# Key distances moved behind the next sample's projections in a token-mixing, attention and expert kernel

## The chip, the cores and the metric

The kernel runs on one core of a Trainium2 chip. The core has TensorE (PE, matrix products into eight PSUM banks), VectorE (DVE), ScalarE (ACT), GpSimd (POOL) and SyncE (SP, which issues the transfers). Each runs its own list of instructions in order, and they wait for each other through semaphores. The metric is the device time of one execution in microseconds (us).

## The reference

32 samples go through three layers. Cut to what matters here:

```python
def tok(x, ...):                      # x: 32 x 64 x 256 x 4
    q, k, v = proj(Wq), proj(Wk), proj(Wv)          # 256 x 256 per sample
    ew, ek = exp(w_bias * local_mask), exp(k)
    num, den = ew @ (ek * v), ew @ ek
    y = sigmoid(q) * num / den
    return layernorm(y @ out_w + out_b + flatten(x)) * ln_g + ln_b

def attn(h, ...):                     # 384 tokens, 16 heads of 16
    Q, K, V = h @ Wq.T + bq, h @ Wk.T + bk, h @ Wv.T + bv
    landmarks = K[:, :, landmark_idx, :]
    C_Q, C_K = sq_dists(Q, landmarks), sq_dists(K, landmarks)   # max(|x|^2 + |l|^2 - 2 x.l, 0)
    Phi_Q, Phi_K = exp(-C_Q / temperature), exp(-C_K / temperature)
    W = exp(-C_K[:, :, landmark_idx, :] / temperature) + REG * eye
    Y, n = solve(W, Phi_K.T @ V), solve(W, sum(Phi_K))
    return (Phi_Q @ Y) / max(Phi_Q @ n, 1e-10) @ Wo.T + bo

h = concatenate([tok(x), txt])        # 256 + 128 tokens of 256
h = h + attn(layernorm(h))
h = h + ffn(layernorm(h))             # two layers with routed low-rank experts
```

## The kernel before

The landmark indices name few distinct tokens, so the program for 16 slots runs; in it CH, the number of head groups, is 2. It has two phases over the 32 samples. The systems phase (`systems_phase`, L431, to about 845 us) does the first layer, the projections and distances of the attention, and the small linear systems; the output phase does the rest. The change touches the systems phase alone.

There a software pipeline (`pipeline`, L86) runs on each engine. In turn t each stage works on sample t - skew. TensorE's list is `order` (L483): a stage, its index and its skew; what stands in it is run from left to right in every turn:

- "kv" and "q" (L631, L646, skew 2): key, value and query projections of the first layer, into banks 0, 1 and 2
- "den" and "num" (L662): the products with exp(w_bias), "den" after ScalarE's exponentials `ek` (L785), "num" after VectorE's products of exponentials and values (L953, `opening`)
- "cq" (L729 to L732, skew 5): the query distances, banks 3 and 4
- "t", "xt", "z": turns of the key kernels, of the normalised rows XN, and right sides
- "ak", "aq": attention's key and query projections; "h" (L681): the first layer's output; "v" (skew 4): attention's values, banks 0, 1 and 2
- "ck" (L729 to L732, skew 4, the last of the turn): the key distances, banks 3 and 4, from keys KT, squares KS and the landmark matrices LL. GpSimd makes LL (`landmarks`, L925) once the low halves of the keys are there.

A bank may be written again when its last user has freed it (`Ring.wait`, L126). Which banks a stage uses is `own` (L492 to L495). "v" leaves banks 0 to 2 to ScalarE, which frees each with its copy `take_v` (L843). ScalarE's order in a turn ends with the takes of "ak" and "aq" (L831 to L834), `split_x` (XS L775 and XO L778, for the sample two turns ahead) and `take_v`. `split_x` waits for the "h" of two samples back (L774), which is the "h" of the same turn. On VectorE the turn begins with the steps of the inverse deviation (`dev`, small instructions, lines 381 to 397, with one step of a linear solver before every second of them from sample 14 on). Between them stand the norms of the landmarks (L1045) and the clamps (L1065) of "ck", then `opening`. After the last step come `denominator` (L962), the clamps of "cq", and the rest. The normalised rows XN (L807) need the last step of `dev`, and "xt" on TensorE needs XN. The key kernels (L853) need the clamps of "ck".

Of the kernel before, what the change touches and what calls it, by code (L numbers as in the profile page):

```python
# [19 lines left out]
NT = 3  # L20
# [410 lines left out]
def systems_phase(nc, ins, t, slots, spill, solver=None):  # L431
# [4 lines left out]
    CH = HA // hpc  # L436
# [8 lines left out]
    with ExitStack() as ctx, nc.Block() as block:  # L445
# [3 lines left out]
        def sem(name):  # L449
# [30 lines left out]
        Z = sb("z", [P, 2, CH, R])  # L480
        W = sb("w", [P, 2, CH, slots])

        order = ([("kv", 0, 2), ("kv", 1, 2), ("q", 0, 2), ("den", 0, 2), ("num", 0, 2)]  # L483
                 + [("cq", i, 5) for i in range(CH)] + [("t", i, 5) for i in range(NT * TB)]
                 + [("xt", 0, 4), ("xt", 1, 4)] + [("z", i, 5) for i in range(ZB)]
                 + [("ak", 0, 4), ("ak", 1, 4), ("aq", 0, 4), ("aq", 1, 4), ("h", 0, 2)]
                 + [("v", i, 4) for i in range(NT)] + [("ck", i, 4) for i in range(CH)])
        per = {stage: sum(1 for job in order if job[0] == stage) for stage, _, _ in order}
        ready = {s: Signal(sem("ready_" + s), n) for s, n in per.items()}
        free = {s: Signal(sem("free_" + s), n) for s, n in per.items()}  # L490
# [456 lines left out]
        def _(ve):  # L947
            def v_exp_k(i):
                def step(x):
                    ve.wait_ge(ek_made.sem, ek_made.upto(x, i))  # L950
                    if x.follows(2):
                        ve.wait_ge(ready["num"].sem, ready["num"].upto(x, back=2))
                    ve.tensor_tensor(EK[:, x.par, i, 1, :], EK[:, x.par, i, 0, :], ring.bank("kv", i)[:, M:2 * M],  # L953
                                     ALU.mult).then_inc(free["kv"].sem, 1)
                return step
# [39 lines left out]
            def deviation(n):  # L995
                def step(x):
                    if n == 0:
                        if not (isinstance(x.s, int) and x.s == N):
                            ve.wait_ge(stat1.sem, stat1.upto(x))
                        if x.follows(1):  # L1000
                            ve.wait_ge(stat2.sem, stat2.upto(x, back=1))
                        if x.follows(1):
                            ve.wait_ge(free["h"].sem, free["h"].upto(x, back=1))
                        if x.follows(2):
                            ve.wait_ge(xn_made.sem, xn_made.upto(x, back=2))
                    if solver and n % 2 and x.s >= 14:
                        solver.advance(1, ve, 0)
                    inverse_deviation(ve, x, ST, RS, rs_made, n)
                return step
# [32 lines left out]
            def landmark_norm(i):  # L1042
                def step(x):
                    ve.wait_ge(ready["ck"].sem, ready["ck"].upto(x, i))
                    ve.tensor_tensor_reduce(LD[:, i, :], ring.bank("ck", i)[:, T:TL], t.diag[:, :], 1.0, 0.0,  # L1045
                                            ALU.mult, ALU.add, LN[:, i:i + 1]).then_inc(ln_made.sem, 1)
                return step

            def clamp(stage, i):
                width = TL if stage == "ck" else T  # L1050

                def step(x):
                    if stage == "cq":
                        ve.wait_ge(ready[stage].sem, ready[stage].upto(x, i))
                    else:
                        ve.wait_ge(ln_made.sem, ln_made.upto(x, i))
                    if i >= 2:
                        made = pk_made if stage == "ck" else pq_made
                        ve.wait_ge(made.sem, made.upto(x, i - 2))
                    elif stage == "ck":  # L1060
                        if x.follows(1):
                            ve.wait_ge(pq_made.sem, pq_made.upto(x, CH - 2 + i, back=1))
                    else:
                        ve.wait_ge(pk_made.sem, pk_made.upto(x, CH - 2 + i))
                    ve.tensor_scalar(CK[:, i % 2, 0:width], ring.bank(stage, i)[:, 0:width], LN[:, i:i + 1], 0.0,  # L1065
                                     ALU.subtract, ALU.max).then_inc(free[stage].sem, 1)
                return step
# [43 lines left out]
            dev = [(2, deviation(n), 1) for n in range(rows + 1)] + [(3, deviation(n), 1) for n in range(rows + 1, rows + 12)]  # L1111
            norms = [(5 if CH == 2 else 4, landmark_norm(i)) for i in range(CH)]
            clamps = [(5 if CH == 2 else 4, clamp("ck", i)) for i in range(CH)]
            rest = [(5, right_sides(i, part)) for i in range(ZB) for part in range(4)]
            opening = [(2, v_exp_k(0)), (2, v_exp_k(1))]
            if CH == 2:
                head = [dev[6]] + norms + [dev[7], clamps[0], dev[8], clamps[1], dev[9], opening[0], dev[10], opening[1]]
                tail = []
            else:
                head = opening + dev[6:11]  # L1120
                tail = [step for i in range(CH) for step in (norms[i], clamps[i])]
# [715 lines left out]
def computation(nc, ins, out, banks, marks, semaphore, slots):  # L1837
# [3 lines left out]
    with ExitStack() as ctx:  # L1841
# [31 lines left out]
        with ExitStack() as scope:  # L1873
            t.systems = systems_tensors(nc, scope, slots)
            landmark_tables(nc, ins, slots, t)
            systems_phase(nc, ins, t, slots, spill, solver)
# [89 lines left out]
```

## Time and profile before

| | us |
|---|---|
| median of the runs | 1752.45 (1750.6 to 1753.89) |
| the profiled execution | 1750.11 |
| its span in the trace | 1748.3 |
| TensorE busy in the span | 1627.8 (93%) |
| VectorE busy | 1383.3 (79%) |
| ScalarE busy | 837.3 (48%) |
| GpSimd busy | 427.8 (24%) |

The span is the stretch from the first to the last instruction; about 1.8 us of the execution lie around it. Weight loads (PEld) overlap the matrix products (PE). Matmuls are pipelined, so one starts before the one ahead of it has ended, and their ends are modelled; starts are the safer measure of how fast they follow each other. An "idle" time in a row is what the engine stood before that instruction, with the engine and line that released it.

### The profile page before, as it was taken

To read this page: it belongs to the slowest core of one execution; us is meant where nothing else is said; L and a number is where in the kernel's file an instruction comes from. 1 tells how busy PE (TensorE), PEld (TensorE's weight loads), DVE (VectorE), ACT (ScalarE), POOL (GpSimd) and SP (SyncE) were. 2 spreads that over 40 slices of the span, in tenths; PEclk is the share of its full clock that TensorE was granted. 3 is DMA by queue.
4 is the path that set the end of the run, shared out by engine and by line. 5 is a ranking of instruction groups with operands and counts; after the bars stand their busy time and mean duration, and the time that the engine had idled before them with its cause. 6 is when DMAs were issued, how large, how long until landed. Compare 5 with 4: busy or idle time off the path is not lost. (4 is left out here: it accounts for less than half of the span.)

```text
span 1748.3 us, 34876 instructions
## 1 busy us (share of the span) xinstructions
PE 1627.8 (93%) x11116; PEld 1584.2 (91%) x11116; DVE 1383.3 (79%) x4362; ACT 837.3 (48%) x1680; POOL 427.8 (24%) x534
## 2 busy tenths in 40 slices
PE   1599999999999999998599999999999999999997
PEld 1499999999999999998499999999999999999997
DVE  2588888888888988887678888889888887677673
ACT  1467667766667676666233323333333333333331
POOL 1344444443443444343200101101011010010100
PEclk9999999999999999999799999999999999999999
DMA  4211122221222221201200111101111011010110
GB/s 120 82 58 53 55 68 68 71 68 44 61 68 71 68 62 43 86 26 57 66 29 29 56 40 52 55 28 55 53 33 55 28 55 58 28 55 32 51 37 20
DMA packets 73659, 93.67 MB, mean 54 GB/s; under 512 B 32318, under 2 KB 51712, under 8 KB 73568
## 3 DMA queue, kind: packets, MB, share of 16 engines
q1 hardware_dynamic: 71616, 91.05, 17.1%
q10 hardware_dynamic: 1952, 1.66, 0.4%
q8 instruction: 26, 0.43, 0.1%
q14 instruction: 65, 0.53, 0.1%
HBM read 53.30 MB, written 39.39 MB: 53 GB/s over the span
## 5 line engine op out<-in xcount | busy, mean ns | idle before, releaser
L406 PE MATMUL bank<-w,b_hid 128*128 128x284 f32 x2304 | 324.2, 297 | 0.2 <-DVE b_hid L1714 0.2
L406 PE MATMUL bank<-b_xt,w 128*128 128x384 f32 x1536 | 318.6, 343 | 0.0
L406 PEld LDWEIGHTS bank<-w,b_hid 128*128 128x128 f32 x2304 | 309.0, 189 | 0.6 <-DVE b_hid L1714 0.4
L406 PEld LDWEIGHTS bank<-b_xt,w 128*128 128x128 f32 x1536 | 269.0, 190 | 0.0
L1635 ACT ACTIVATE b_hid<-bank 128x384 fp32r<-128x384 f32 x256 | 126.0, 492 | 260.8 <-PE bank L1570 260.8
L1669 POOL TENSOR_TENSOR b_yy<-b_yl,bz 128x272 f32<-128x272 f32 x32 | 23.2, 725 | 683.0 <-DMA b_yl<-y_spill 683.0
L1714 DVE SCALAR_TENSOR_TENSOR b_hid<-bank,b_hid 128x384 fp32r<-128x384 f32 x256 | 142.1, 555 | 23.4 <-ACT b_hid L1635 22.1
L915 POOL TENSOR_TENSOR a_ks<-a_kw,a_ks 128x400 fp32r<-128x400 f32 x64 | 102.7, 1605 | 166.8 <-ACT a_ks L834 166.8
L662 PE MATMUL bank<-a_ew,a_ek 128*128 128x256 f32 x512 | 118.9, 386 | 15.8 <-ACT a_ek L785 15.8
L1065 DVE TENSOR_SCALAR a_ck<-bank,a_ln 128x384 f32<-128x384 f32 (+1 forms) x128 | 79.0, 622 | 58.5 <-PE bank L732 58.5
L662 PEld LDWEIGHTS bank<-a_ew,a_ek 128*128 128x128 f32 x512 | 96.8, 194 | 29.1 <-ACT a_ek L785 16.5
L969 DVE RECIPROCAL a_de<-a_de 128x256 f32<-128x256 f32 x64 | 107.4, 1719 | 0.1
L889 POOL TENSOR_TENSOR a_h<-a_h,a_ln_g 128x256 f32<-128x256 f32 x64 | 45.7, 737 | 234.3 <-ACT a_h L799 234.3
L1653 ACT ACTIVATE b_e<-b_d 128x9 f32<-128x9 f32 x64 | 13.2, 206 | 174.4 <-DVE b_d L1780 165.0
L1570 PE MATMUL bank<-b_zt,lora_b 96*128 96x384 f32 x256 | 86.7, 339 | 0.1
L406 PE MATMUL bank<-wo,b_ot 128*128 128x256 f32 x576 | 80.5, 286 | 1.2 <-DVE b_ot L1724 1.2
L406 PE MATMUL bank<-a_xt,a_attn_wk 128*128 128x400 f32 x384 | 78.3, 352 | 1.2 <-DVE a_xt L1020 1.2
L406 PE MATMUL bank<-a_attn_wv,a_xt 128*128 128x256 f32 x576 | 79.1, 291 | 0.0
L775 ACT ACTIVATE a_xs<-a_x 128x1024 fp32r<-128x1024 f32 x32 | 66.8, 2088 | 25.5 <-PE bank L681 17.7
L406 PEld LDWEIGHTS bank<-wo,b_ot 128*128 128x128 f32 x576 | 76.2, 193 | 1.6 <-DVE b_ot L1724 1.6
L631 PE MATMUL bank<-a_wkv_hi,a_xs 128*128 128x128 f32 x256 | 59.5, 275 | 19.4 <-DVE a_xs L1025 19.3
L1677 POOL TENSOR_TENSOR b_h<-b_h,bo 128x768 f32<-128x768 f32 x32 | 59.2, 1850 | 66.1 <-DMA b_h<-h_spill 55.9
(214 smaller groups left out, 3909.0 us busy)
## 6 DMA issues: line engine op xcount, KB each, us to landing
a_x<-in_x SPq DMA_DIRECT2D x64, 256.0 KB, 3.9
h_spill<-a_h SPq DMA_DIRECT2D x32, 384.0 KB, 4.2
pq_spill<-a_pq SPq DMA_DIRECT2D x32, 384.0 KB, 4.1
b_pq<-pq_spill SPq DMA_DIRECT2D x32, 384.0 KB, 3.4
b_h<-h_spill SPq DMA_DIRECT2D x32, 384.0 KB, 3.8
out<-b_out SPq DMA_DIRECT2D x32, 384.0 KB, 2.5
a_h<-in_txt SPq DMA_DIRECT2D x32, 128.0 KB, 2.1
a_pk<-in_w SPq DMA_DIRECT2D x1, 568.0 KB, 3.7
```

Source lines behind the costliest of these rows:

```text
L406: mm = pe.matmul(out, a, b, start=start and n == 0, stop=stop and n == len(passes) - 1)
L631: pe.matmul(o[:, :, h * C:(h + 1) * C], XS[:, x.par, h, i * P:(i + 1) * P], wkv_hi[:, :].rearrange("p (a n) -> p a n", a=2), start=(h == 0 ...
L662: mm = pe.matmul(ring.bank(stage)[:, hp * L:(hp + 1) * L], EK[:, x.par, sc, which, hp * P:(hp + 1) * P], ew[:, sc, :], start=(sc == 0), st ...
L775: act.activation(XS[:, x.par, :, :], X[:, x.par, :, :].rearrange("p l h -> p h l"), ACT.Copy)\
L889: po.tensor_tensor(H[:, x.par, i, :], H0[:, i, :], ln_g[:, :], ALU.mult).then_inc(hg_made.sem, 1)
L915: po.tensor_tensor(square[:, 1, i, :], whole[:, i, :], square[:, 0, i, :], ALU.subtract)\
L969: ve.reciprocal(DE[:, i, :], DE[:, i, :]).then_inc(de_made.sem, 1)
L1065: ve.tensor_scalar(CK[:, i % 2, 0:width], ring.bank(stage, i)[:, 0:width], LN[:, i:i + 1], 0.0, ALU.subtract, ALU.max).then_inc(free[stage ...
L1570: pe.matmul(ring.bank("hid", i)[:, 0:T], lo_b[:, own], ZT[0][:, :], start=False, stop=True)\
L1635: act.activation(HID[:, x.par, 0, i, :], ring.bank("hid", i)[:, 0:T], ACT.Relu)\
L1677: po.tensor_tensor(H[:, x.par, :, :], H[:, x.par, :, :], bo[:, :].unsqueeze(1).broadcast_to([P, NT, M]), ALU.add).then_inc(hb_made.sem, 1)
L1714: ve.scalar_tensor_tensor(out=HID[:, x.par, 1, i, :], in0=ring.bank("hid", i)[:, 0:T], scalar=0.0, in1=HID[:, x.par, 0, i, :], op0=ALU.max ...
```

## The change

The key distances "ck" get skew 5 and stand behind "q", ahead of "den", in the program of 16 slots (CH is 2). So those of a sample are made in the next turn, behind the "kv" and "q" of the sample three further on. VectorE's head of the turn does `opening` first, then the norms and the clamps of "ck". The program for more slots keeps its order.

```diff
-        order = ([("kv", 0, 2), ("kv", 1, 2), ("q", 0, 2), ("den", 0, 2), ("num", 0, 2)]
+        late = [("ck", i, 5 if CH == 2 else 4) for i in range(CH)]
+        order = ([("kv", 0, 2), ("kv", 1, 2), ("q", 0, 2)] + late * (CH == 2) + [("den", 0, 2), ("num", 0, 2)]
...
-                 + [("v", i, 4) for i in range(NT)] + [("ck", i, 4) for i in range(CH)])
+                 + [("v", i, 4) for i in range(NT)] + late * (CH != 2))
...
-                head = [dev[6]] + norms + [dev[7], clamps[0], dev[8], clamps[1], dev[9], opening[0], dev[10], opening[1]]
+                head = [dev[6], opening[0], dev[7], opening[1], dev[8]] + norms + [dev[9], clamps[0], dev[10], clamps[1]]
```

TensorE, before, at the end of a turn of the loop and the start of the next: `a_attn_wv` is "v", `a_kt` and `a_ks` are "ck", `a_wkv` is "kv". In brackets are the semaphores that an instruction waits for.

```order
541 L406 MATMUL bank<-a_attn_wv,a_xt 128x256 [waits a_free_ak]
542 L406 MATMUL bank<-a_attn_wv,a_xt 128x256 x5
543 L726 ISA [waits a_free_ak]
544 L406 MATMUL bank<-a_kt,a_ll 128x400 [waits a_free_aq,a_ll_made]
545 L406 MATMUL bank<-a_kt,a_ll 128x400 x2
546 L731 MATMUL bank<-a_ks,a_bd 128x400 [waits a_ks_low]
547 L732 MATMUL bank<-a_ks,a_bd 128x400
548 L406 MATMUL bank<-a_kt,a_ll 128x400 [waits a_free_aq,a_ll_made,a_free_ak]
549 L406 MATMUL bank<-a_kt,a_ll 128x400 x2
...
554 L631 MATMUL bank<-a_wkv_hi,a_xs 128x2x64 [waits a_free_v,a_xo_made,a_xs_low]
555 L634 MATMUL bank<-a_wkv_lo,a_xo 128x2x64
```

And TensorE at the same place of the changed program (`a_wq` is "q", `a_ew,a_ek` is "den"):

```order
541 L406 MATMUL bank<-a_attn_wv,a_xt 128x256 [waits a_free_ak]
542 L406 MATMUL bank<-a_attn_wv,a_xt 128x256 x5
...
545 L632 MATMUL bank<-a_wkv_hi,a_xs 128x2x64 [waits a_free_v,a_xo_made,a_xs_low]
546 L635 MATMUL bank<-a_wkv_lo,a_xo 128x2x64
...
561 L647 MATMUL bank<-a_xs,a_wq_hi 128x256 [waits a_free_v]
...
568 L649 MATMUL bank<-a_xo,a_wq_lo 128x256
569 L406 MATMUL bank<-a_kt,a_ll 128x400 [waits a_free_aq,a_ll_made,a_free_ak]
570 L406 MATMUL bank<-a_kt,a_ll 128x400 x2
...
577 L663 MATMUL bank<-a_ew,a_ek 128x256 [waits a_free_z,a_ek_made]
```

"kv", which waits for the banks of "v", now follows "v" directly; "ck" stands between "q" and "den", and is a turn later.

VectorE, before, in the head of a turn (L1045 norms, L1065 clamps, L953 products of exponentials and values, L1190 and L1194 the solver, the rest deviation steps):

```order
788 L1045 ISA a_ld,a_ln<-bank,diag 128x16
...
792 L1190 TENSOR_TENSOR v_pr<-v_a,v_row 128x24x9
793 L393 TENSOR_TENSOR a_rs<-a_rs 128x5
794 L1065 TENSOR_SCALAR a_ck<-bank,a_ln 128x400
795 L395 SCALAR_TENSOR_TENSOR a_rs<-a_rs 128x5
796 L1065 TENSOR_SCALAR a_ck<-bank,a_ln 128x400
797 L1194 TENSOR_REDUCE v_rd<-v_pr 128x24
798 L397 SCALAR_TENSOR_TENSOR a_rs<-a_rs 128x5
799 L953 TENSOR_TENSOR a_ek<-a_ek,bank 128x256
800 L393 TENSOR_TENSOR a_rs<-a_rs 128x5
801 L953 TENSOR_TENSOR a_ek<-a_ek,bank 128x256
```

And VectorE at the same place of the changed program:

```order
788 L954 TENSOR_TENSOR a_ek<-a_ek,bank 128x256
789 L1191 TENSOR_TENSOR v_pr<-v_a,v_row 128x24x9
790 L393 TENSOR_TENSOR a_rs<-a_rs 128x5
791 L954 TENSOR_TENSOR a_ek<-a_ek,bank 128x256
792 L395 SCALAR_TENSOR_TENSOR a_rs<-a_rs 128x5
793 L1046 ISA a_ld,a_ln<-bank,diag 128x16
...
797 L1195 TENSOR_REDUCE v_rd<-v_pr 128x24
798 L397 SCALAR_TENSOR_TENSOR a_rs<-a_rs 128x5
799 L1066 TENSOR_SCALAR a_ck<-bank,a_ln 128x400
800 L393 TENSOR_TENSOR a_rs<-a_rs 128x5
801 L1066 TENSOR_SCALAR a_ck<-bank,a_ln 128x400
```

The two products of exponentials have moved ahead of the norms and the clamps. The number of deviation steps behind the last of the four is the same; two more of them stand ahead of the first clamp.

## Rows read from the trace of the kernel before

**Rows 1.** The page, part 1: busy time, share of the span, instructions of each engine.

```profile
PE 1627.8 (93%) x11116; PEld 1584.2 (91%) x11116; DVE 1383.3 (79%) x4362; ACT 837.3 (48%) x1680; POOL 427.8 (24%) x534
```

**Rows 2.** Busy time by stretch: from and to, length, busy us and instructions per engine.

```profile
core 0: us, PE busy (x) PEld busy (x) DVE busy (x) ACT busy (x) POOL busy (x), PEclk, DMA share, GB/s
...
450.00:550.00 100.00, 97.92 (x657) 94.41 (x657) 86.66 (x237) 68.87 (x128) 41.81 (x59) 1.00 0.21 62
```

**Rows 3.** Waits, 150 to 750 us: who for whom, total us, times, longest.

```profile
DVE a_ck L1065 <- PE bank L732: 50.4, 50, 1.9
...
PE bank L406 <- POOL a_ll L925: 12.0, 23, 0.5
```

**Rows 4.** TensorE in order of time: start, us, instruction; "v" of turns 4, 31, 33.

```profile
100.33 2.48 PE L406 MATMUL bank<-a_attn_wv,a_xt 128*128 128x256 f32 x18
...
747.44 2.48 PE L406 MATMUL bank<-a_attn_wv,a_xt 128*128 128x256 f32 x18
...
795.32 2.49 PE L406 MATMUL bank<-a_attn_wv,a_xt 128*128 128x256 f32 x18
797.64 0.71 PE L406 MATMUL bank<-a_kt,a_ll 128*128 128x400 f32 x3
```

**Rows 5.** TensorE, one turn (21), in order of time.

```profile
506.14 1.94 PE L681 MATMUL bank<-a_ow,a_yt 128*128 128x256 f32 x8
507.73 2.48 PE L406 MATMUL bank<-a_attn_wv,a_xt 128*128 128x256 f32 x18
510.75 0.81 PE L406 MATMUL bank<-a_kt,a_ll 128*128 128x400 f32 x3 [0.53 <-POOL a_ll L925]
...
512.67 0.22 PE L631 MATMUL bank<-a_wkv_hi,a_xs 128*128 128x128 f32 x1
...
515.44 3.62 PE L662 MATMUL bank<-a_ew,a_ek 128*128 128x256 f32 x16
518.71 0.87 PE L406 MATMUL bank<-a_qt,a_ll 128*128 128x384 f32 x3
...
521.29 0.49 PE L693 MATMUL bank<-ident,a_xn 128*128 128x128 f32 x3
```

**Rows 6.** ScalarE in the same turn.

```profile
508.18 2.09 ACT L775 ACTIVATE a_xs<-a_x 128x1024 fp32r<-128x1024 f32 x1
510.30 1.06 ACT L778 ACTIVATE a_xo<-a_xs 64x1024 fp32r<-64x1024 f32 x1
511.27 0.90 ACT L843 ACTIVATE a_va<-bank 128x256 f32<-128x256 f32 x3
513.80 0.39 ACT L785 ACTIVATE a_ek<-bank 128x256 f32<-128x256 f32 x1 [1.63 <-PE bank L634]
...
517.72 1.59 ACT L807 ACTIVATE a_xn<-a_h,a_rs 128x256 f32<-128x256 f32 x3 [0.45 <-DVE a_rs L390]
```

**Rows 7.** GpSimd in the same turn: the landmark matrices.

```profile
508.98 1.71 POOL L925 TENSOR_TENSOR a_ll<-a_kt,a_bd 128x128 fp32r<-128x128 f32 x4 [1.42 <-DVE a_kt L1037]
```

**Rows 8.** VectorE in the same turn.

```profile
514.09 0.62 DVE L1065 TENSOR_SCALAR a_ck<-bank,a_ln 128x400 f32<-128x400 f32 x1
...
515.61 0.41 DVE L953 TENSOR_TENSOR a_ek<-a_ek,bank 128x256 f32<-128x256 f32 x1
...
517.43 0.16 DVE L390 SCALAR_TENSOR_TENSOR a_rs<-a_rs 128x5 f32<-128x5 f32 x1
...
519.96 0.62 DVE L1065 TENSOR_SCALAR a_ck<-bank,a_ln 128x384 f32<-128x384 f32 x1 [1.74 <-PE bank L732]
```

**Rows 9.** Groups by form, 150 to 750 us: busy us, mean ns of one, idle before.

```profile
L843 ACT ACTIVATE a_va<-bank 128x256 f32<-128x256 f32 x75 | 22.5, 366 | 0.0
```

**Rows 10.** TensorE, in order of time: after two waits, and later.

```profile
818.54 0.77 PE L406 MATMUL bank<-a_qt,a_ll 128*128 128x384 f32 x3 [1.57 <-DVE a_ck L1065]
...
855.57 4.21 PE L406 MATMUL bank<-wo,b_ot 128*128 128x256 f32 x18 [1.17 <-DVE b_ot L1724]
...
882.24 2.29 PE L406 MATMUL bank<-wo,b_ot 128*128 128x256 f32 x18
```

**Rows 11.** A stretch behind the idle start of the output phase, columns as in rows 2.

```profile
855.00:860.00 5.00, 4.21 (x18) 3.91 (x18) 1.54 (x4) 0.00 (x0) 0.62 (x1) 0.50 0.00 0
```

## The prediction, made before the changed kernel ran

> **What bounds the kernel now.** I read the share of each engine first: TensorE is busy for 93% of the span, more than any other [rows 1], and in a stretch of 100 us inside the systems phase for 97.9 [rows 2]. Then the waits of the steady part, 150 to 750 us: TensorE waits there for one thing only, GpSimd's landmark matrices LL, once a turn and 0.5 us at a time [rows 3]; VectorE waits more, but for TensorE. So the period of a turn is TensorE's own work plus that one wait. The first "v" products of turns 4 and 31 begin at 100.33 and 747.44 us [rows 4]: 27 periods, 23.97 us each. The third view is one turn of all engines in order of time, about 506 to 522 us [rows 5 to 8]; the same pattern repeats in every turn.
>
> In that turn the last output product "h" ends at 508.08, "v" starts at 507.73 (matmuls overlap) and "ck", the key distances, at 510.75, 3.02 later [rows 5]. In turn 33, where nothing makes it wait, "ck" starts 2.32 after "v" (795.32 to 797.64) [rows 4]. So the wait costs 0.70 in starts, more than the 0.53 that the row shows, since an unhindered matmul starts before the one ahead of it has ended. Its first three matmuls also take 0.81 instead of 0.71: together **0.80 us a turn**. Its releaser ends at 508.98 + 1.71 = 510.69, 0.06 before it starts [rows 7].
>
> **The change, part by part.**
>
> *The wait that goes.* "ck" now runs after the next turn's "kv" and "q", so it starts some 3.7 us later, at about 514.5 in this turn's time, while LL is there at 510.69. The wait vanishes wherever it stands: in the turns 4 to 32, 29 of them. 29 x 0.80 = 23.2 us off.
>
> *What "ck" covered.* This decides the case. Behind "v" on TensorE now stands "kv" of the next turn. It writes banks 0 and 1 (and "q" bank 2), the banks that "v" has just filled (own, L494; the order rows show the wait on a_free_v). They are free when ScalarE has copied v out, and that copy (L843) stands on ScalarE behind split_x: XS from 508.18 for 2.09, XO from 510.30 for 1.06, and only then, at 511.27, the three copies [rows 6], 366 ns each [rows 9]. split_x can't start earlier: it waits for this turn's "h" (L774), which ends at 508.08, 0.10 before. So the first bank is free at 511.27 + 0.37 = 511.64. Before, "kv" began at 512.67, behind "ck", and never met this. Now TensorE could begin "kv" at 507.73 + 2.32 = 510.05 and begins at 511.64 + 0.06 = 511.70 (0.06 as for LL above). That is 1.65 us in starts, and I give its first matmuls the same 0.10 of slow start, which no row of the steady part shows for this form (0 to 0.10 is the bound). **1.75 us a turn.** The last copy ends at 511.27 + 0.90 = 512.17. The second half of "kv" starts later than that, at about 512.6 (8 of the 24 products in 2.77 us), so the copies for banks 1 and 2 cost nothing.
>
> *How often.* The copy is late only where split_x stands before it, turns 4 to 31: 28 turns. In turn 32 there is no sample left to split, so that turn only loses its LL wait. 28 x 1.75 = 49.0 us on. The net in a turn is +0.95, and the period becomes 23.97 + 0.95 = 24.92. As a loop: "h" ends, XS, XO, the first copy, then TensorE's whole turn from "kv" to "h"; "ck" is now inside that loop and no longer beside it.
>
> *The rest of the turn, 0.95 later.* "kv" and "q" take 515.44 - 512.67 = 2.77, "ck" 512.67 - 510.75 less the slow start = 1.82, so "den" starts at 511.80 + 4.59 = 516.4. Before, the first exponential (L785) came at 513.80, 1.13 after "kv" began, and "den" 1.64 after it, with no wait; now "den" comes 3.5 after it. No wait there. "cq" starts 3.27 after "den" [rows 5], at 519.7.
> VectorE's new head does the two products of exponentials (0.41 each) first, then waits idle for "ck", ready about 516.5. It then has the norms, both clamps (0.62 each) and the rest of the deviation steps. Before, from the first clamp to the last step it took 517.43 + 0.16 - 514.09 = 3.5, with 0.75 of the exponentials' products in it [rows 8]; so 2.75 now, plus 0.6 for norms and one solver step ahead of the first clamp: 519.9. The clamp that frees bank 3 for "cq" ends at about 517.8, 1.9 before "cq". The normalised rows XN (L807, 1.59 on ScalarE) follow the last step: ready at 521.5, wanted by "xt" at 521.29 + 1.0 = 522.3. So this chain, the tightest, has 0.8 us to spare. VectorE's clamps of "cq" come at 521.0 (before 519.96), and VectorE is free at about 520.6, 0.4 earlier. kernels_k on ScalarE falls into the gap after the exponentials. No DMA is moved on its queue; the stores of h wait for GpSimd's affine step, 2 us later in the turn, and have a turn's time. I cost all this at nothing, and each 0.1 us by which the 0.8 is overrun would cost 2.8 us.
>
> *Ends of the phase.* Up to turn 4 no "ck" exists. From turn 34 there is no "kv", "q" or "den", so "ck" stands directly before "cq" in both kernels; two deviation steps (0.2 each) now lie ahead of the clamps, which takes some 0.8 off in all where XN is waited for. The output phase is untouched.
>
> **Sum**: +49.0 - 23.2 - 0.8 = +25.0 on the profiled execution's 1750.1 us, so 1775.1. That execution lies 2.3 below the median of the runs, 1752.45; on the median it is 1777.5, and I say **1777**. Bounds: a slow start of 0 for "kv" takes 2.8 off; a wait after bank release of 0.15 rather than 0.06 would add 2.5.
>
> **The rivals.**
>
> *Faster.* The LL wait goes and "kv" finds its banks free. That gives 1752.45 - 23.2 - 0.8 = 1728. It needs the first copy done by 509.99, 1.65 earlier; it breaks even at 0.95 earlier. For it: the copy itself needs only "v", done 0.8 after its start; in the rows it waits for nothing but ScalarE's order. Against it: ScalarE runs its list in order, XS starts 0.10 after the end of "h", and both keep their places [rows 5, 6]. 4 in 100. Between, where something shortens the wait to some 0.8, is no change: 4 in 100.
>
> *VectorE's chain becomes a second wait.* If norms, clamps and solver steps take over 0.8 longer than I put them, "xt" waits for XN as well, or "cq" for its bank. For it: the solver steps differ in size from turn to turn. Against: 0.8 to spare, and VectorE waits for TensorE 50 times for 50.4 us in the steady part [rows 3]. With 0.5 us a turn over, 28 x 0.5 = 14 more: 1791. 10 in 100.
>
> *The clock falls.* A gap of 1.6 us a turn could cost TensorE its 2.4 GHz. At the granted clock of 0.50, 1.2 GHz, behind the idle start of the output phase, 18 matmuls of the form "w" take 4.21, and 2.29 later at full clock [rows 10, 11], 1.84 times. If "kv" and "q" alone ran so, 2.77 x 0.84 x 28 = 65 more: 1842. Against: after a wait of 1.57 us at 818.54 the first three matmuls take 0.77, not slow. The Trainium skill, "TensorE: Matmul & The Clock Gate", section "A second HAM failure mode: psum-queue depth-cycling", says that a kernel whose TensorE idles briefly at each change of PSUM banks can swing between the two levels; by that rule this rival would win, and the row at 818.54 speaks against it. 2 in 100.
>
> **How the numbers follow.** My forecast has 80 in 100 and its own range 1769 to 1782. The range should hold 8 in 10: I take 1769 to 1788, the bounds above with the lower half of the second rival; the faster case, the unchanged one, the clock and the upper half of the second rival stay out. What a measurement can tell from no change here is about 0.2%, 3.5 us: faster 0.04, within it 0.04, slower 0.92.
>
> **What would show it.** In the changed kernel's trace: "kv" (L632) with an idle time of about 1.5 us before it, released by ScalarE's copy of v, in 28 turns; no wait of "ck" for LL before turn 34; 24.9 us from one "v" to the next; "den", "cq" and "xt" without waits, at full clock; VectorE idle about 1.5 us ahead of the norms. A period of 23.2 would prove the faster rival; a wait at "xt" for XN or at "cq" for the clamp the second; a granted clock under 1 in the steady part the third. I'd be wrong if XS started earlier against "h", or if the copy ahead of "kv" isn't what frees its bank.

## The result, and the profile after

| | before | after |
|---|---|---|
| median of the runs, us | 1753.17 (1750.6 to 1754.99) | 1807.74 (1805.61 to 1808.82) |
| the profiled execution's span, us | 1748.3 | 1806.5 |
| TensorE busy in the span, us | 1627.8 | 1655.1 |
| one turn of the steady part, us | 23.97 | 24.95 or 26.49 |

The changed kernel is slower, ratio 1.0313 (1.0294 to 1.0333). The forecast was 1777, 25 more than the 1752.45 known for before when it was made; measured are 54.6 more. The direction held and the time lies outside the range.

The page of the changed kernel, part 1 and the clock line of part 2, where before had [rows 1]:

```profile
PE 1655.1 (92%) x11116; PEld 1611.1 (89%) x11116; DVE 1389.1 (77%) x4362; ACT 842.5 (47%) x1680; POOL 426.4 (24%) x534
...
PEclk9999999999999999999969999999999999999999
```

TensorE issues the same 11116 matmuls and is busy for 27.3 us more. A mere wait adds nothing to the busy time, so something runs slower. The clock line hides it: each of its digits is a mean over 45 us. Busy time by stretch, where before had [rows 2], shows it:

```profile
core 0: us, PE busy (x) PEld busy (x) DVE busy (x) ACT busy (x) POOL busy (x), PEclk, DMA share, GB/s
450.00:550.00 100.00, 94.13 (x601) 90.58 (x600) 80.98 (x216) 65.95 (x121) 40.32 (x56) 0.96 0.20 59
523.00:525.90 2.90, 2.84 (x24) 2.84 (x25) 2.87 (x18) 1.31 (x5) 0.97 (x2) 0.99 0.33 121
525.90:529.30 3.40, 3.40 (x12) 3.37 (x11) 0.41 (x4) 0.60 (x1) 0.00 (x0) 0.50 0.01 2
529.30:533.00 3.70, 3.70 (x19) 3.29 (x19) 3.38 (x17) 1.69 (x4) 0.00 (x0) 1.00 0.00 0
```

The granted clock of 1.00 in [rows 2] is 0.96 now, and inside one turn it is 0.50, the 1.2 GHz level, for 3.4 us (525.90 to 529.30) and 0.99 to 1.00 on both sides. TensorE was at work throughout that stretch. Below, such a stretch is called a fall of the clock. The waits of the changed kernel, 150 to 750 us, where before had [rows 3]:

```profile
DVE a_ld L1046 <- PE bank L733: 58.8, 46, 2.5
PEld bank L632 <- ACT a_va L844: 36.8, 22, 1.7
PE bank L632 <- ACT a_va L844: 33.9, 23, 1.6
...
ACT a_xn L808 <- DVE a_rs L390: 12.8, 23, 0.9
```

The wait for LL has gone and the wait of "kv" for ScalarE's copies of v has come, as forecast. TensorE in order of time, the same part of two turns in a row; [rows 5] show the same place of before:

```profile
519.10 2.48 PE L406 MATMUL bank<-a_attn_wv,a_xt 128*128 128x256 f32 x18
523.06 0.33 PE L632 MATMUL bank<-a_wkv_hi,a_xs 128*128 128x128 f32 x1 [1.48 <-ACT a_va L844]
...
526.00 1.20 PE L406 MATMUL bank<-a_kt,a_ll 128*128 128x400 f32 x3
527.00 0.54 PE L732 MATMUL bank<-a_ks,a_bd 128*128 128x400 f32 x1
...
545.59 2.48 PE L406 MATMUL bank<-a_attn_wv,a_xt 128*128 128x256 f32 x18
549.54 0.33 PE L632 MATMUL bank<-a_wkv_hi,a_xs 128*128 128x128 f32 x1 [1.47 <-ACT a_va L844]
...
552.41 0.71 PE L406 MATMUL bank<-a_kt,a_ll 128*128 128x400 f32 x3
```

From the start of "v" to that of "kv" it is 3.96 (forecast: 2.32 + 1.65). In the first turn "ck" then runs at 1.20 us for three products, in the next at 0.71. The idle time is the same in both. The 27 periods from "v" of turn 4 (104.40) to that of turn 31 (802.79) are 12 of 24.94 to 25.0 us, 14 of 26.46 to 26.54, and a first one of 28.09. Over all 28 waits the clock falls in 16 turns. It falls 0.99 us after "kv" has begun in the first, where it stays down for 6.9 us, twice as long as elsewhere, and 1.83 to 2.80 after it in the other 15.

ScalarE in the same turn, where before had [rows 6]:

```profile
519.55 2.10 ACT L776 ACTIVATE a_xs<-a_x 128x1024 fp32r<-128x1024 f32 x1
521.68 1.06 ACT L779 ACTIVATE a_xo<-a_xs 64x1024 fp32r<-64x1024 f32 x1
522.64 0.90 ACT L844 ACTIVATE a_va<-bank 128x256 f32<-128x256 f32 x3
```

One further stretch was slow, before the first "v". TensorE at "den" of the start-up, after:

```profile
88.73 5.41 PE L663 MATMUL bank<-a_ew,a_ek 128*128 128x256 f32 x16 [0.74 <-ACT a_ek L786]
```

and before:

```profile
86.35 3.72 PE L662 MATMUL bank<-a_ew,a_ek 128*128 128x256 f32 x16 [0.74 <-ACT a_ek L785]
```

It doesn't take the change for this. In e9_late_landmarks below, which has TensorE's order of before, the same products are slow too:

```profile
87.25 5.41 PE L662 MATMUL bank<-a_ew,a_ek 128*128 128x256 f32 x16 [0.73 <-ACT a_ek L785]
```

**Where the 58.2 us between the spans are.** "v" of turn 4 starts 4.07 later: 1.69 from the rows of after and before, and 2.38 that were there before them. This start-up differs from trace to trace: in e4_dve_only, again with TensorE's order of before, that "v" starts at 104.58, later than in after. So the 4.07 are not counted to the change. Then come 27 periods. 27 x 0.98 = 26.5 is the wait as forecast. The clock adds 14 x 1.53 = 21.4, and 3.1 in the first period. With the 4.07 that is 55.1, and the starts of "v" of turn 31 lie 55.35 apart. The other 2.9 come in turn 32 and after, one more wait and one more fall among them. So the forecast mechanism is worth about 27 us, and the clock 21.4 + 3.1 + 1.5 = 26.

### The profile page after: what moved, and what is told of

The parts are those of the page before. It is cut to its first block and busy times, and to the rows that moved or that the text cites. A ratio compares the mean times of both kernels' runs of the same rounds, so it can differ in the third digit from the quotient of the medians.

```text
span 1806.5 us, 34864 instructions
## 1 busy us (share of the span) xinstructions
PE 1655.1 (92%) x11116; PEld 1611.1 (89%) x11116; DVE 1389.1 (77%) x4362; ACT 842.5 (47%) x1680; POOL 426.4 (24%) x534
## 5 line engine op out<-in xcount | busy, mean ns | idle before, releaser
L632 PEld LDWEIGHTS bank<-a_wkv_hi,a_xs 128*128 128x128 f32 x256 | 50.5, 197 | 67.0 <-ACT a_va L844 40.2
L854 ACT ACTIVATE a_pk<-a_ck,rate 128x400 f32<-128x400 f32 x64 | 37.4, 622 | 90.7 <-DVE a_ck L1066 90.7
```

What stands on the lines that cost most here:

```text
L632: pe.matmul(o[:, :, h * C:(h + 1) * C], XS[:, x.par, h, i * P:(i + 1) * P], wkv_hi[:, :].rearrange("p (a n) -> p a n", a=2), start=(h == 0 ...
L854: act.activation(PK[:, x.par % KB, i, :], CK[:, i % 2, :], ACT.Exp, scale=t.rate[:, 0:1])\
```

## The experiments

Before is timed anew beside each group of runs; its medians were 1753.6 to 1754.5 us beside the experiments. "Idle" is TensorE's at the wait in question, once a turn. Idle time, period and clock are those of the one traced execution of each kernel.

| kernel | us | ratio to before (95%) | idle | period | clock, 150 to 750 us |
|---|---|---|---|---|---|
| after | 1807.74 | 1.0313 (1.0294 to 1.0333) | 1.48 | 24.95, 26.49 | 0.96 |
| e1_copies_first | 1734.28 | 0.9883 (0.9868 to 0.9898) | none | 23.22 | 1.00 |
| e2_filled | 1781.69 | 1.0154 (1.0138 to 1.0169) | none | 24.96 | 1.00 |
| e3_pe_only | 1856.38 | 1.0578 (1.0562 to 1.0594) | 1.47 and 0.3 to 1.0 | 25.95 to 29.33 | 0.93 |
| e4_dve_only | 1753.79 | 0.9995 (0.9986 to 1.0004) | as before | 23.96 | 1.00 |
| e5_before_copies_first | 1751.3 | 0.9989 (0.9979 to 1.0) | as before | 23.97 | 1.00 |
| e10_fill9 | 1782.23 | 1.0162 (1.0134 to 1.0191) | 0.40 | 24.95 | 1.00 |
| e7_between | 1748.02 | 0.9969 (0.9955 to 0.9983) | 0.40 | 23.87 | 1.00 |
| e6_fill6 | 1804.64 | 1.0284 (1.0267 to 1.0301) | 0.76 | 24.95, 26.48 | 0.96 |
| e8_fill3 | 1803.79 | 1.0279 (1.0262 to 1.0296) | 1.12 | 24.95, 26.48 | 0.96 |
| e9_late_landmarks | 1773.54 | 1.0112 (1.0094 to 1.013) | 0.99, at "ck" | 24.45 | 1.00 |
| e11_later_landmarks | 1866.34 | 1.065 (1.063 to 1.0671) | 1.81, at "ck" | 25.28, 26.83, 30.12 | 0.92 |
| e12_apart | 1822.42 | 1.0387 (1.037 to 1.0405) | 1.47, apart from "kv" | 26.37 | 1.00 |

The theory after the first comparison has two steps: ScalarE's order makes "kv" wait, and the idle time then costs TensorE its clock in about half of the turns. The rivals: VectorE's new head has a part in it, the new order of TensorE lowers the clock by itself, or the copies aren't what "kv" waits for.

### Taking the wait away: the copies of v ahead of split_x

On the changed kernel:

```diff
-                               (5, kernels_q), (4, take("ak")), (4, take("aq")), (0, split_x), (4, take_v), (0, high_weights)],
+                               (5, kernels_q), (4, take("ak")), (4, take("aq")), (4, take_v), (0, split_x), (0, high_weights)],
```

> Edit: the changed kernel, with ScalarE's copies of v put ahead of the split of x, so that the banks of v come free while v still runs. Theory A (the loss is the wait of kv for those copies, and the clock falls only because of that wait): the 28 waits of about 1.5 us are gone, the granted clock of the systems phase is back to 1.00, the period is 23.97 - 0.80 = about 23.2, the time about 1753 - 24 = 1729 (1725 to 1737). Theory B (kv waits for something else that ends at the same time, or the order of ScalarE only moves the wait to the exponentials that den needs, since the split now stands before them): period 24 or more, time 1753 or more.

1734.28 us, faster than both kernels. Three views of it, busy time by stretch, TensorE in order of time, and ScalarE in the same turn:

```profile
150.00:750.00 600.00, 600.00 (x4035) 582.70 (x4033) 530.20 (x1422) 432.00 (x802) 263.63 (x363) 1.00 0.22 65
```

```profile
519.53 2.48 PE L406 MATMUL bank<-a_attn_wv,a_xt 128*128 128x256 f32 x18
521.85 0.22 PE L632 MATMUL bank<-a_wkv_hi,a_xs 128*128 128x128 f32 x1
```

```profile
520.64 0.38 ACT L844 ACTIVATE a_va<-bank 128x256 f32<-128x256 f32 x1 [0.80 <-PE bank L406]
...
522.33 2.08 ACT L776 ACTIVATE a_xs<-a_x 128x1024 fp32r<-128x1024 f32 x1
```

The first copy waits only for "v", "kv" starts 2.32 after "v", and TensorE is busy for 600 of 600 us at full clock. XS now waits behind the copies, 2.8 after "v" has begun, and nobody waits for it. The period of 23.22 is 0.75 under before. The traced execution took 1727.15 us, the other three 1734.11 to 1735.0, at a mean clock of 0.985 to 0.987 over the whole execution in place of 0.990; so some falls may have come back in those three, which no trace shows. So the whole loss hangs on the order of two stages on ScalarE, and the move of "ck" is worth 1.2% once the banks that "kv" needs come free in time. The same edit on the kernel before:

> Edit: the kernel before, with ScalarE's copies of v ahead of the split of x, as in the first experiment. Theory A (the copies' place matters only where kv stands directly behind v): the wait for the landmark matrices, 0.53 idle a turn, stays as it is, the period stays 23.97, the time 1754 within 0.3%. Rival (the new order of ScalarE is itself worth the gain of the first experiment): below 1745.

1751.3 us, ratio 0.9989, with the wait for LL unchanged (24 times, 12.4 us). It brings next to nothing alone (at most 0.2%): in before, "ck" covers the copies. The gain needs both edits.

### Keeping the wait, without the idle time

On the changed kernel, 12 products that nothing reads stand behind "v", in turns 4 to 31 (x.s is the sample); the outputs don't change:

```diff
+            def filler(x):
+                if CH != 2 or isinstance(x.s, int) and x.s >= N - 4:
+                    return
+                for _ in range(12):
+                    pe.matmul(ring.bank("num")[:, 0:M], wa["v"][:, 0, 0, 0:P], wa["v"][:, 0, 0, :], start=True, stop=True,
+                              skip_group_check=True)
...
-            pipeline(pe, [(skew, step_of[stage](i)) for stage, i, skew in order], peel=8)
+            pipeline(pe, [(skew, step_of[stage](i)) for stage, i, skew in order] + [(4, filler)], peel=8)
```

> Edit: the changed kernel, with 12 products of 256 columns into the free bank of num put behind v on TensorE in the turns 4 to 31; nothing reads them. They take about 12 x 0.129 = 1.55 us and fill the idle time of 1.5 us without removing the wait. Theory A (the half of the loss that I had not forecast is the clock, which falls after the idle time): clock 1.00, every period 24.9 to 25.0, time 1775 to 1781, that is 1753 + 25. Theory C (the further loss is another wait or a late VectorE): the time stays at about 1808, with periods of 25.9 on average.

1781.69 us and a clock of 1.00, with "kv" as late as before the filling: periods of 24.95 to 25.02. More work makes the changed kernel 26 us faster. What is left is 27.2 over the kernel before, near the sum of the prediction (+25.0), which has no clock term, and 0.7 us over the range I had given for this run. TensorE's new order doesn't lower the clock by itself; with the idle time filled the clock stays up.

### The two halves of the change

> Edit: the kernel before, with VectorE's new head of the turn alone. Theory A (all of the loss comes from TensorE's order): the clamps move back by less than 1.5 us, cq and XN have 2 us to spare, no new wait of TensorE: 1753, within 0.2%. Rival (VectorE's order takes part in the loss): over 1757, with waits of TensorE for the clamps or for XN.

VectorE's new head alone on the kernel before: 1753.79, no difference. Then TensorE's new order with VectorE's old head:

> Edit: TensorE's order of the changed kernel, with VectorE's head of the turn as before (norms and clamps ahead of the products of exponentials and values). VectorE then waits for ck, ready at 516.5 in the prediction's turn, before it makes the products that num needs: ready at about 519.1 where num wants them at 518.0. Theory A: a second wait of about 1.1 us a turn at num, so 28 x 1.1 = 31 over the changed kernel, about 1839, with a clock at or below the changed kernel's. Rival: the order on VectorE makes no difference, about 1808.

1856.38, over the 1839 that I had expected. Its waits, 150 to 750 us:

```profile
PE bank L632 <- ACT a_va L844: 32.4, 22, 1.6
...
PE bank L663 <- DVE a_ek L954: 14.5, 21, 1.0
```

VectorE stands at the clamps while "num" waits for its products, and with two idle times a turn the clock is 0.93. The second half of the change is needed and does what it is for. The period of the turns without a fall, 25.95, is 1.00 over that of the changed kernel where I had put 1.1; the miss is again the clock, which I had under-priced.

### How long an idle time it takes beside "kv"

The same filler with 3, 6 and 9 products, and one kernel that puts the copies between XS and XO (split_x in two stages):

```diff
-                               (5, kernels_q), (4, take("ak")), (4, take("aq")), (0, split_x), (4, take_v), (0, high_weights)],
+                               (5, kernels_q), (4, take("ak")), (4, take("aq")), (0, split_x), (4, take_v), (0, split_xo), (0, high_weights)],
```

> Edit: the changed kernel with 6 filling products behind v in place of 12: about 0.78 us filled, about 0.7 of the idle time left, the wait for the copies unchanged. Theory A (the clock falls after an idle time of 1.5 us and not after 0.5 as in the kernel before): somewhere between the two it turns. If 0.7 is short enough, the clock is 1.00, the period 24.97 and the time 1781 as with 12. Rival (any idle time at this place costs in proportion): half of the clock's loss, about 1795.

> Edit: the changed kernel with 3 filling products behind v, about 1.1 us of idle time left. Theory A: some turns run with a fallen clock, fewer or as many as with 1.5 us; the time lies between 1781 and 1808. By the rival of proportion 1801. No filling product changes the 24.97 us of the turns whose clock stays up.

> Edit: the changed kernel with 9 filling products behind v, which leaves about 0.4 us of the idle time. With 6 (0.78 left) the clock fell in as many turns as with none, with 12 in none, and with the copies between the halves of the split (0.40 left) in one. Theory A (a limit between 0.53 and 0.78 us of idle time, not a cost in proportion): clock 1.00, every period 24.97, time 1781. Rival (the filling products change something else, and 9 behave like 6): 1804.

> Edit: the changed kernel with the copies of v between the two halves of the split of x on ScalarE: XS, copies, XO. The first bank is then free 1.0 us earlier than in the changed kernel: kv waits 0.65 us in starts (about 0.5 idle) in place of 1.65. Theory A (the wait is set by what stands ahead of the copies, and an idle time of 0.5 leaves the clock up): clock 1.00, period 23.2 + 0.75 = 23.95, the same as the kernel before, time 1750 to 1756. If the clock fell for some other reason than the length of the idle time (the place of ck, say), the time would be 1775 or more.

With 6 products, busy time by stretch, and below it one of its waits, TensorE in order of time:

```profile
150.00:750.00 600.00, 582.41 (x3765) 561.85 (x3764) 478.93 (x1262) 392.90 (x725) 237.99 (x324) 0.96 0.20 58
```

```profile
521.34 0.33 PE L632 MATMUL bank<-a_wkv_hi,a_xs 128*128 128x128 f32 x1 [0.76 <-ACT a_va L851]
```

With 3 products, busy time by stretch:

```profile
150.00:750.00 600.00, 574.32 (x3695) 553.75 (x3694) 478.70 (x1261) 392.69 (x725) 237.80 (x324) 0.96 0.20 58
```

And with 9 products, the same two views:

```profile
150.00:750.00 600.00, 590.31 (x3966) 569.36 (x3966) 495.21 (x1314) 404.91 (x746) 245.31 (x336) 1.00 0.21 60
```

```profile
534.12 0.33 PE L632 MATMUL bank<-a_wkv_hi,a_xs 128*128 128x128 f32 x1 [0.39 <-ACT a_va L851]
```

With 0.76 us idle the loss is the full one, with 1.12 and with 1.48 it is no greater: 15 or 16 turns of 28 lose 1.53 each. With 3 products the first fall is again one of twice the length. With 0.40 the loss is all but gone (no fall in e10_fill9, a single slower period of 25.48 in e7_between). So the loss is not in proportion to the idle time: with 0.76 idle neither of the two times I had named (1781 or 1795) came about. e7_between also sizes the wait itself: its copies come 1.06 earlier, and its period is 24.95 - 1.06 = 23.89 as worked out, 23.87 as measured.

### Is it the length alone, or what stands beside it?

[Rows 10] hold an idle time of 1.57 with no fall, and in the kernel before 0.5 a turn cost nothing. Two theories: by L the length decides, by P the neighbours, "kv" with its narrow products of 128 columns. On the kernel before, GpSimd makes LL later:

```diff
-            stages = [(3, affine), (5, system), (4, low_square("ak")), (4, landmarks), (4, low_square("aq"))]
+            stages = [(3, affine), (5, system), (4, low_square("ak")), (4, low_square("aq")), (4, landmarks)]
```

> Edit: the kernel before (ck at the end of the turn), with GpSimd's landmark matrices made after the low squares of the queries, so that LL is there about 1.1 us later (after 511.8 in place of 510.69 in the prediction's turn) and the wait of ck grows from 0.53 to about 1.6 us idle. Theory A (idle time of that length lowers the clock, whatever causes it and wherever it stands): periods of 25.1 where the clock stays up and about 1.5 more in half of the turns, 1753 + 29 x 1.1 + 14 x 1.5 = about 1806. Rival (the clock falls in the changed kernel because of what stands around kv, not because of the idle time): clock 1.00, 1785.

TensorE in order of time, at the wait of "ck":

```profile
521.86 0.81 PE L406 MATMUL bank<-a_kt,a_ll 128*128 128x400 f32 x3 [0.99 <-POOL a_ll L925]
```

LL came only 0.5 later, so the idle time was 0.99 and not the 1.6 I had aimed at, and the time of 1773.54 lies under both that I had named. The clock is 1.00 with it. Beside "kv" 0.76 was enough for the fall; here 0.99 is not. That spoke for P. To reach the length of the changed kernel, two more products into a scratch tensor stand ahead of LL on GpSimd, on top of the last edit:

```diff
+        junk, junk_made = sb("junk", [P, CH if CH == 2 else 1, P if CH == 2 else 1], FR), Signal(sem("junk_made"), 2)
...
+                    po.tensor_tensor(
+                        junk[:, i, :].rearrange("p (h k) -> p h k", h=hpc),
+                        KT[:, 0, i // CPO, T:TL].unsqueeze(1).broadcast_to([P, hpc, slots]),
+                        a["bd_2"][:, i % CPO, :].rearrange("p (h k) -> p h k", h=hpc), ALU.mult)\
+                        .then_inc(junk_made.sem, 1)
```

> Edit: the kernel before with the late landmark matrices of the last experiment, and two more small products on GpSimd ahead of them, written to a scratch tensor, so that ck waits about 0.86 us longer: 1.86 idle a turn where the last experiment had 1.00 with the clock at 1.00, and the changed kernel 1.48 with a clock of 0.96. Theory L (length alone decides, and the limit at this place is above 1.0): the clock falls in about half of the turns, periods of 25.3 and 26.8, time 1820 or more. Theory P (the place decides: here the idle time stands between v and ck, both of wide matmuls, and kv comes after; in the changed kernel it stands right ahead of kv): clock 1.00, all periods 25.3, time 1773.5 + 29 x 0.86 = 1798.

The same view, two turns in a row:

```profile
518.44 0.81 PE L406 MATMUL bank<-a_kt,a_ll 128*128 128x400 f32 x3 [1.81 <-POOL a_ll L934]
...
543.71 1.05 PE L406 MATMUL bank<-a_kt,a_ll 128*128 128x400 f32 x3 [1.81 <-POOL a_ll L934]
544.57 0.54 PE L732 MATMUL bank<-a_ks,a_bd 128*128 128x400 f32 x1
```

1866.34: P fails as the only cause. After 1.81 us idle ahead of "ck" the clock falls too, in the second turn shown and not in the first; in all it falls in 20 turns of 28. It falls 0.1 to 1.4 us after "ck" has begun, so partly within the first products, before "kv", and in 8 turns it stays down for 10.3 us, which makes the period of 30.12. So length counts here as well, only more of it is needed. The last run tests the place the other way round. On the changed kernel, 12 products that nothing reads stand between the wait for the banks of v and "kv"; the idle time stays:

```diff
+            def apart(x):
+                if CH != 2 or isinstance(x.s, int) and not 3 <= x.s <= 30:
+                    return
+                ring.wait(pe, "kv", 0, x)
+                for _ in range(12):
...
+            pipeline(pe, [(2, apart)] + [(skew, step_of[stage](i)) for stage, i, skew in order], peel=8)
```

> Edit: the changed kernel with 12 products of 256 columns (1.55 us, nobody reads them) between the wait for the banks of v and kv; the idle time of 1.48 us stays and is only parted from kv. Theory P (the idle time lowers the clock because kv follows it directly): clock 1.00, all periods 24.97 + 1.55 = 26.5, time 1781 + 28 x 1.55 = about 1825. Theory L (length alone): the clock falls in as many turns as in the changed kernel, time 1808 + 43 = about 1851.

TensorE in order of time (L773 are the added products):

```profile
531.46 1.69 PE L773 MATMUL bank<-a_attn_wv 128*128 128x256 f32 x12 [1.47 <-ACT a_va L852]
532.99 0.22 PE L632 MATMUL bank<-a_wkv_hi,a_xs 128*128 128x128 f32 x1
```

And busy time by stretch of the same kernel:

```profile
150.00:750.00 600.00, 566.21 (x3821) 546.37 (x3820) 470.98 (x1239) 382.91 (x706) 231.59 (x317) 1.00 0.20 58
```

The same idle time, 1.47 in all 28 turns, and the clock stays at 1.00. Every period is 26.37: 24.95 and 12 products. So the length alone doesn't decide either. An idle time beside "kv" lowers the clock regularly from somewhere between 0.40 and 0.76 us on; with 12 products of 256 columns in between, 1.47 doesn't; ahead of the 400-column "ck" 0.99 doesn't and 1.81 does. This holds for the steady part; in the start-up an idle time of 0.73 or 0.74 ahead of the 256-column "den" was followed by slow products in after and e9_late_landmarks, and not in before.

**What stays open.** Which turns lose their clock, and the exact rule behind it. The kernel's work repeats from turn to turn, and the idle time too, but the fall comes 1.83 us after the start of "kv" in one turn, 2.80 in another and not at all in a third. "kv" itself was never made of wide products, so that its narrow ones are what counts is only argued.

## Why the prediction was right and wrong, point by point

- **The LL wait goes, 0.80 a turn**: right. e1_copies_first, where nothing takes its place, gains 23.97 - 23.22 = 0.75.
- **"kv" waits for the copies behind split_x, 1.75 a turn**: right. The idle time is 1.46 to 1.56 in exactly 28 turns, "kv" starts 3.96 after "v" against 3.97 forecast. In order of time: XS, XO, the copies, at the lengths of [rows 6]. The net per turn is 0.98 where the fall stays out, forecast 0.95. That moving only these copies removes it (e1_copies_first) shows it to be the cause.
- **VectorE's head costs nothing**: right alone (e4_dve_only) and in the change. XN is done at 506.08 + 1.59 = 507.67 and "xt" starts at 508.67, 1.0 to spare where I had 0.8. TensorE waits nowhere else in the steady part. The norms wait for "ck" for 0.97 and 0.73 in a turn without a fall (1.5 in all was forecast).
- **The rival with the second wait** didn't come about; **the faster one** neither. e1_copies_first is that case made: 1734.28 where the rival had 1728, and 1727.15 in its traced execution.
- **The clock**: here the prediction failed. The step "After a wait of 1.57 us at 818.54 the first three matmuls take 0.77, not slow" led to a clock term of nothing and to 2 in 100 for its rival. Measured are 26 us, nearly half of the whole loss of 54.6, by the falls as well as by what filling the idle time gave back. The row was true and the inference from it wrong. It shows one event, and even in the changed kernel 12 of 28 equal waits are followed by no fall. It looks at the first three products after the wait, while the fall comes 0.99 to 2.80 us after "kv" has begun, from "kv" to "ck"; looking later would not have helped at this one, since the clock was still 1.00 from 818 to 846 us. And it stands in the tail of the phase, ahead of 384-column products; ahead of 400-column ones 0.99 (e9_late_landmarks) doesn't bring a fall either. The neighbour of the new wait was "kv". The Trainium skill, "TensorE: Matmul & The Clock Gate", section "A second HAM failure mode: psum-queue depth-cycling", tells of a kernel whose TensorE idles briefly between groups of products as it cycles through PSUM banks, and whose clock swings between its two levels. That spoke for the rival, and the trace agrees: 1.48 us idle once a turn where "kv" waits for a bank that "v" has used, and a granted clock that goes from 1.00 to 0.50 and back in 16 turns.
- **The rival's own size** was wrong as well. It had "kv" and "q" slow in every turn, 65 us and 1842 in all. A fall lasts 3.4 us, costs 3.4 x (1 - 1/1.84) = 1.55 by the factor of [rows 10], 1.53 measured, and comes in 16 turns of 28, in one of them at twice the length. So 17 x 1.53 = 26, not 65.
- **The range**: 1769 to 1788 had no clock in it. Without the fall the time is 1781.69 (e2_filled), inside the range, so it is this term that puts 1807.74 outside.

## What to carry to other kernels

When an operation moves, ask what it covered where it stood: here "ck" hid 1.65 us of another engine's queue, and the queue's order had to change with it for the move to pay. A new idle time on a TensorE that was always busy costs its length and perhaps the clock as well; price both, give the second a real chance, and keep the wait short or fill it, since here filling it with useless products gave back 26 us. One wait without a fall is no evidence that many will stay without one. Look for the fall by the granted clock of short stretches, up to some 3 us after the work resumes, and not only at the first products or in a coarse clock line.

## What the runs showed of the hardware that was not expected

- After a short idle time the granted clock fell to 0.50 while TensorE was working again, 1.83 to 2.80 us after its start in 15 turns, and stayed there for 3.4 us (525.90 to 529.30). After 1.81 us idle ahead of "ck" it fell 0.1 to 1.4 us after the start (e11_later_landmarks).
- The loss goes in steps: 0.40 us idle beside "kv" brought one fall in the 56 turns of two kernels, and 0.76, 1.12 and 1.48 cost the same 1.53 in about every other turn.
- The neighbours count: 1.47 us idle, followed by 12 products of 256 columns and then "kv", left the clock at 1.00 in the steady part; so did 0.99 ahead of "ck", and 1.81 did not.
